# The front of a gated delta-rule kernel rebuilt: loads by column group, pair 0's decays on other engines, a new order of steps

## What was changed

- The packed weights of a pair lie by column group (q, k, v0, v1, two of z), and pair 0's are loaded in four transfers: k, q, v0 with v1, z. The constants are split: the identity first, the masks and the rest later; the level masks come as bytes instead of being cast from f32; `dt_bias` and `A_log` come in one load; the matrix of ones is set by GpSimd.
- The gates stand at the first places of the order. Pair 0's rows are made by eight matmuls (each gate column, broadcast, against the upper triangle) into two PSUM banks; VectorE forms pair 0's differences from there and ScalarE its own-token exponentials. Rows of pairs 1 to 7 still go through HBM.
- The conv order is k, q, v0, v1. The silu of k is a step of its own, as are those of q and of both values.
- The identity that each pair's inverse starts from (`t16`, `u16`) was copied by VectorE; now GpSimd copies it for pairs 0 and 1, and for pairs 2 to 7 it is loaded from HBM, in two transfers for each of the two tiles.
- PLACES is new for all steps of all pairs.

```diff
-CONV = ("k", "v0", "v1", "q")
+CONV = ("k", "q", "v0", "v1")
+SIL = {"k": 0, "v0": 1, "v1": 2}
...
-    ("fill", "k"): (1, 33, 152, 217, 394, 525, 656, 786), ("fill2", "k"): (2, 38, 159, 223, 398, 528, 659, 791),
-    ("eye", 1): (9, 18, 264, 401, 555, 640, 785, 895), ("tap3", "k"): (10, 48, 175, 245, 413, 549, 676, 810),
-    ("n16", 0): (99, 146, 323, 423, 540, 669, 802, 917), ("eye", 0): (100, 136, 308, 389, 511, 658, 726, 787),
-    ("n16", 1): (101, 171, 326, 427, 543, 686, 805, 920), ("w", 0): (103, 181, 331, 437, 546, 689, 807, 922),
...
+    ("gate", 0): (1,), ("fill", "k"): (2, 44, 161, 226, 381, 518, 659, 772), ("gate", 1): (3,),
+    ("siluk", 0): (16, 74, 191, 296, 462, 570, 707, 846), ("cap", 0): (17, 59, 93, 177, 344, 430, 604, 686),
+    ("w", 0): (71, 186, 332, 445, 552, 695, 814, 926), ("t", 0): (72, 192, 334, 452, 559, 711, 817, 929),
...
+        FIRST_ROWS = [X_BANK, R_BANK]
+
         @block.sync
         def _(sp):
+            def first_weights(c0, c1):
+                return sp.dma_start(wt[:, 0, c0:c1].rearrange("p c s k n -> p (c s k n)"),
+                                    wqkvz[:, 0, c0:c1].rearrange("p c s k n -> p (c s k n)"))
+
             sp.dma_start(xs[:], x.rearrange("(t p) d -> p t d", p=P)).then_inc(s_x, 16)
-            sp.dma_start(cst[:], c32).then_inc(s_cst, 16)
-
-            sp.dma_start(wt[:, 0, 0], wqkvz[:, 0]).then_inc(s_wt_first, 16)
+            sp.dma_start(cst[:, 0], c32[:, 0]).then_inc(s_ident, 16)
+            first_weights(COL["k"], COL["k"] + 1).then_inc(s_wt_k, 16)
+            sp.dma_start(wba_sb[:], wba.rearrange("(k p) n -> p k n", p=P)).then_inc(s_gatew, 16)
+            sp.dma_start(dta_sb[:], dta.partition_broadcast(P)).then_inc(s_gatew, 16)
             sp.dma_start(cw[:], convw).then_inc(s_cw, 16)
-            sp.dma_start(wt[:, 0, 1], wqkvz[:, 1]).then_inc(s_wt[0], 16)
-            sp.dma_start(wba_sb[:], wba.rearrange("(k p) n -> p k n", p=P)).then_inc(s_gatew, 16)
-            sp.dma_start(dtb_sb[:], dtb.partition_broadcast(P)).then_inc(s_gatew, 16)
-            sp.dma_start(alog_sb[:], alog.partition_broadcast(P)).then_inc(s_gatew, 16)
+            first_weights(COL["q"], COL["q"] + 1).then_inc(s_wt_q, 16)
+            sp.dma_start(cst[:, 1:5], c32[:, 1:5]).then_inc(s_cst, 16)
+            first_weights(COL["v0"], COL["v1"] + 1).then_inc(s_wt_v, 16)
+            sp.dma_start(eye[:], eye16[:, 0:2]).then_inc(s_eye, 16)
+            sp.dma_start(levm[:], lev).then_inc(s_lev, 16)
+            first_weights(COL["z"], GW // HD).then_inc(s_wt[0], 16)
...
             def load_rows(p):
-                need(sp, s_cap, p - 2, 2, 2)
-                need(sp, s_exb, p - 2, 1, 1)
+                if p > 2:
+                    need(sp, s_cap, p - 3, 2, 2)
+                    sp.wait_ge(s_exb, p)
...
+            load_weights(1)
+            sp.wait_ge(s_growc, 1)
+            sp.dma_start(rowsc, grows[:]).then_inc(s_growst, 16)
+            sp.wait_ge(s_growst, 16)
+            load_rows(1)
+            load_rows(2)
+            load_out_weights(0)
+            load_out_weights(1)
...
+            def start_inverse(p, which):
+
+                if p < 2:
+                    return
+                if which == 0:
+                    need(sp, s_xp, p - 2, 6, 6)
+                    need(sp, s_tup, p - 2, 6, 6)
+                    dst, ready = t16, s_tu
+                else:
+                    need(sp, s_y, p - 2, 4, 4)
+                    dst, ready = u16, s_ut
+                for b in range(2):
+                    sp.dma_start(dst[:, p % 2, 4 * b:4 * b + 4].rearrange("p m i -> p (m i)"),
+                                 eye16[:, 1:5].rearrange("p m i -> p (m i)")).then_inc(ready[p % 2], 16)
+
+            run({"weights": weights, "rows": rows, "owts": owts, "eye": start_inverse})
...
+                    for s in range(2):
+                        for v in range(2):
+                            for c in range(NT):
+                                at_col = (NT * v + c) * P
+                                mm = nc.tensor.matmul(FIRST_ROWS[s][:, at_col:at_col + P],
+                                                      scal[:, C_G, 2 * s + v, c:c + 1].to_broadcast([P, P]), upper,
+                                                      start=True, stop=True)
+                        mm.then_inc(s_first_rows, 1)
...
-            def silu_first(p, _):
+            def silu_keys(p, _):
 
                 table[0] = "silu"
-                need(act, s_tap, p, 24, 18)
-                a = sil[:, p % 2, 0]
-                nc.scalar.activation(a, a, ACT.Silu)
-
-            def silu(p, k):
+                need(act, s_tap, p, 24, 6)
+                a = sil[:, p % 2, :, 0]
+                nc.scalar.activation(a, a, ACT.Silu).then_inc(s_siluk, 1)
+
+            def silu_values(p, _):
+
                 table[0] = "silu"
-                if k == 0:
-
-                    a = sil[:, p % 2, 1]
-                    nc.scalar.activation(a, a, ACT.Silu).then_inc(s_silu, 1)
-                else:
-                    need(act, s_tap, p, 24, 24)
-                    need(act, s_kk, p - 2, 2, 2)
-                    need(act, s_qsq, p - 2, 1, 1)
-                    nc.scalar.activation(kq[:, p % 2, :, TOK:TOK + OWN], qraw[:], ACT.Silu).then_inc(s_silu, 1)
+                need(act, s_tap, p, 24, 24)
+                a = sil[:, p % 2, :, 1:3].rearrange("p s j t -> p s (j t)")
+                nc.scalar.activation(a, a, ACT.Silu).then_inc(s_siluv, 1)
+
+            def silu_queries(p, _):
+
+                table[0] = "silu"
+                need(act, s_tap, p, 24, 12)
+                need(act, s_kk, p - 2, 2, 2)
+                need(act, s_qsq, p - 2, 1, 1)
+                nc.scalar.activation(kq[:, p % 2, :, TOK:TOK + OWN], qraw[:], ACT.Silu).then_inc(s_siluq, 1)
...
+                if p == 0:
+                    act.wait_ge(s_first_cap, 2)
+                    for s in range(2):
+                        nc.scalar.activation(exb[:, 0, s], FIRST_ROWS[s][:, :].rearrange("p (v c i) -> p v c i", v=2, c=NT)[:, :, 1],
+                                             ACT.Exp).then_inc(s_exb, 1)
+                    return
+                act.wait_ge(s_row[p % 2], rows_loaded(p))
...
+            def cap(p, s):
+
+                if p > 0:
+                    return
+                dve.wait_ge(s_first_rows, s + 1)
+                dve.wait_ge(s_gcol, 1)
+                for n in range(4):
+                    v, c = n // 2, n % 2
+                    ins = nc.vector.tensor_scalar(ex[:, 0, s, v, c], FIRST_ROWS[s][:, n * P:(n + 1) * P], za[:, c, 2 * s + v:2 * s + v + 1], 0.0,
+                                                  ALU.subtract, ALU.min)
+                ins.then_inc(s_first_cap, 1)
...
-            def start_inverse(p, which):
-
-                if p == 0:
-                    dve.wait_ge(s_small, 48)
-                whole = eye[:, 0:4].unsqueeze(1).to_broadcast([P, 2, 4, P])
-                if which == 0:
-                    need(dve, s_xp, p - 2, 6, 6)
-                    need(dve, s_tup, p - 2, 6, 6)
-                    nc.vector.tensor_copy(t16[:, p % 2].rearrange("p (b m) i -> p b m i", b=2), whole).then_inc(s_tu, 1)
-                else:
-                    need(dve, s_y, p - 2, 4, 4)
-                    nc.vector.tensor_copy(u16[:, p % 2].rearrange("p (b m) i -> p b m i", b=2), whole).then_inc(s_ut, 1)
...
-            pool.wait_ge(s_small, 48)
-            nc.gpsimd.tensor_copy(levm[:].rearrange("p k i -> p (k i)"), levf).then_inc(s_levm, 1)
+            nc.gpsimd.memset(ones, 1.0).then_inc(s_bias, 1)
+
+            def first_identities(p, which):
+                if p >= 2:
+                    return
+                if p == 0:
+                    pool.wait_ge(s_eye, 16)
+                whole = eye[:, 1:2].to_broadcast([P, 8, P])
+                if which == 0:
+                    nc.gpsimd.tensor_copy(t16[:, p], whole).then_inc(s_first_t, 1)
+                else:
+                    nc.gpsimd.tensor_copy(u16[:, p], whole).then_inc(s_first_u, 1)
...
             def cap(p, s):
 
+                if p == 0:
+                    return
...
-        "wqkvz": at("W_qkvz").T.reshape(KT, P, HQK, GW).transpose(1, 2, 0, 3),
+        "wqkvz": at("W_qkvz").T.reshape(KT, P, NP, 2, GW // HD, HD).transpose(1, 2, 4, 3, 0, 5),
```

More of the change, by code:

```diff
@@ L68 @@
 PLACES = {
[10 rows of a table removed]
-    ("fill", "q"): (22, 60, 201, 277, 439, 578, 704, 835), ("gate", 1): (23,), ("gate", 2): (24,),
[7 rows of a table removed]
[L87 to L90, removed]
@@ L91 @@
-    ("kk", 0): (68, 124, 285, 371, 499, 637, 763, 893), ("rows", 0): (70, 187, 294, 372, 517, 681),
-    ("exp", 0): (74, 115, 274, 292, 520, 655, 778, 904), ("fill", "vt0"): (77, 89, 335, 377, 488, 630, 771, 935),
-    ("mask", 0): (81, 128, 293, 379, 510, 643, 773, 900), ("fill", "vt1"): (82, 92, 338, 381, 493, 634, 774, 984),
[40 rows of a table removed]
```

(138 more changed lines are left out.)

33 lines of the change are left out of this document (11 added, 22 removed), and 105 rows, old and new, of the table PLACES.

## The program it belongs to

```python
mixed_qkvz = jnp.einsum('bsd,od->bso', layernorm(x), W_qkvz)     # 16 heads of q, k; 32 of v, z; 128 wide
b, a       = jnp.einsum('bsd,od->bso', layernorm(x), W_ba)       # two gate columns per value head
qkv  = silu(causal_depthwise_conv(q, k, v, 4 taps))
beta = sigmoid(b);  g = -exp(A_log) * softplus(a + dt_bias)
q, k = rmsnorm(q) / sqrt(HD), rmsnorm(k) / sqrt(HD)              # per head
g = cumsum(g)                                                    # within a chunk
decay = where(tril, exp(g[:, None] - g[None, :]), 0)
M = where(stril, (beta * k) @ k.T * decay, 0)
T = inverse(I + M)                                               # lower triangular
v_new = T @ (beta * v) - (T @ (beta * k * exp(g))) @ state
out   = (q * exp(g)) @ state + ((q @ k.T) * decay) @ v_new
h = norm_w * rmsnorm(out) * silu(z);  attn = h @ W_out.T
x = x + layernorm(attn)
x = x + layernorm(mixture(layernorm(x)))    # 2 shared and 32 routed experts, 6 chosen per token
```

## Baseline

| | |
|---|---|
| time, median of 3 runs | 324.04 us (323.78 to 324.07) |
| the profiled execution's own time | 325.34 us |
| its span, on the slowest core | 323.5 us (other cores from 316.5 us) |
| TensorE busy | 269.7 us, 83% |
| VectorE busy | 211.9 us, 66% |
| ScalarE busy | 183.2 us, 57% |
| GpSimd busy | 156.6 us, 48% |
| conv and z projections on TensorE | 80.6 us |
| taps on VectorE | 58.4 us |
| decay differences on GpSimd | 48.5 us, 64 of 773 ns |

### One profiled run, no edit

One profiled execution on the slowest core, in us unless ns is written; L12 is line 12 of the kernel. 1 busy time (PEld: TensorE's weight loads), 2 busy tenths in 40 slices (PEclk: granted clock), 3 DMA queues, 4 the chain that ended last, 5 costly groups with the idle time before them and its releaser, 6 DMA issues. The chain is left out here.

```text
span 323.5 us, 6960 instructions; the slowest of 8 cores (316.5 to 323.5 us)
## 1 busy us (share of the span) xinstructions
PE 269.7 (83%) x2589; PEld 224.7 (69%) x2589; DVE 211.9 (66%) x468; ACT 183.2 (57%) x343; POOL 156.6 (48%) x176
## 2 busy tenths in 40 slices
PE   1545868778999899999989999997896763999994
PEld 0344646767867787888778778885785442999883
DVE  2046665689989789779969969987763224235701
ACT  2024679667798858956777887597544451222000
POOL 1010667565989516799896639567581210000000
PEclk9997699999999999999999999999999796799998
DMA  6770510782002920460070169120008960061000
GB/s 163 209 249 28 196 64 4 294 293 67 2 0 68 353 73 0 155 265 8 0 294 4 65 186 346 72 67 2 3 1 264 333 233 0 0 257 40 2 0 16
DMA packets 8697, 37.83 MB, mean 117 GB/s; under 512 B 2132, under 2 KB 3416, under 8 KB 7128
## 3 DMA queue, kind: packets, MB, share of 16 engines
q1 hardware_dynamic: 8664, 37.39, 33.9%
HBM read 37.20 MB, written 0.18 MB: 116 GB/s over the span
## 5 line engine op out<-in xcount | busy, mean ns | idle before, releaser
L522 PE MATMUL fill<-xT,wt 128*128 128x256 f32 (+2 forms) x384 | 80.6, 356 | 10.9 <-DVE sil L1018 7.0
L522 PEld LDWEIGHTS fill<-xT,wt 128*128 128x128 f32 x384 | 62.8, 203 | 20.7 <-DVE sil L1018 9.7
L1018 DVE SCALAR_TENSOR_TENSOR sil<-fill,cw,sil 128x255 f32<-128x255 f32 (+1 forms) x144 | 58.4, 470 | 17.0 <-ACT sil L784 16.7
L1271 POOL TENSOR_SCALAR ex<-grow,scal 128x128 f32<-128x128 f32 x64 | 48.5, 773 | 0.3 <-DMA grow<-rowsc 0.3
L1061 DVE CAST_PREDICATED t<-levm,x_bank 128x512 f16<-128x512 uint8 x48 | 34.0, 708 | 21.0 <-PE x_bank L597 18.5
L784 ACT ACTIVATE sil<-fill,cw 128x256 f32<-128x256 f32 x48 | 20.2, 471 | 32.5 <-PE fill L522 32.3
L880 ACT ACTIVATE x<-x_bank 128x512 f16<-128x512 f32 x40 | 23.8, 595 | 20.1 <-PE x_bank L575 19.9
L1072 DVE CAST_PREDICATED u<-levm,wt_bank 128x512 f16<-128x512 uint8 x48 | 33.7, 702 | 0.9 <-PE wt_bank L604 0.8
L575 PEld LDWEIGHTS x_bank<-t,n 128*128 128x128 f16 x384 | 16.6, 98 | 11.6 <-DVE t L1061 8.0
L575 PE MATMUL x_bank<-t,n 128*128 128x64 f16 x384 | 19.2, 193 | 5.2 <-DVE t L1061 5.2
L1307 POOL TENSOR_TENSOR qx<-cross,exb 128x512 f32<-128x512 f32 x16 | 20.7, 1302 | 0.0
(11 more groups left out here) (185 smaller groups left out, 615.6 us busy)
## 6 DMA issues: line engine op xcount, KB each, us to landing
wt<-wqkvz SPq DMA_DIRECT2D x7, 1536.0 KB, 7.8
w1s<-w SPq DMA_DIRECT2D x7, 768.0 KB, 9.9
wo<-wout SPq DMA_DIRECT2D x8, 512.0 KB, 9.6
grow<-rowsc SPq DMA_DIRECT2D x8, 512.0 KB, 4.2
wt<-w SPq DMA_DIRECT2D x1, 3072.0 KB, 15.5
wt<-wqkvz SPq DMA_DIRECT2D x2, 768.0 KB, 10.1
sil<-w SPq DMA_DIRECT2D x1, 1536.0 KB, 17.7
vtok<-w SPq DMA_DIRECT2D x1, 1024.0 KB, 7.2
```

The costliest lines, as they stand in the source:

```text
L522: mm = nc.tensor.matmul(dst[:, at_col:at_col + TOK - first], w[:, s, kt, c * HD:(c + 1) * HD], xT[:, kt, first:TOK], start=(kt == 0), stop ...
L1018: nc.vector.scalar_tensor_tensor(out=dst, in0=src, scalar=c, in1=dst, op0=ALU.mult, op1=ALU.add).then_inc(s_tap, 1)
L1271: ins = nc.gpsimd.tensor_scalar(ex[:, p % 2, s, v, c], grow[:, p % 2, s, v, c], scal[:, C_G, h, c:c + 1], 0.0, ALU.subtract, ALU.min)
```

## Measured

Change in run time: -2.5%.

The changed kernel takes 315.88 us (median of 4 runs, 314.94 to 316.62), the kernel before 323.91 us on the same chips: a ratio of 0.9753, 95% interval 0.9723 to 0.9784, so about 8.0 us less. The profiled execution has a span of 314.4 us on its slowest core (core 1 again) against 323.5 us.

A forecast was written before the change was run, and what follows sets the result against it. Waiting chains bound the front, TensorE the pipeline from 80 to 240 us. An inverse 24 us earlier, less 30.6 - 18 of displaced work and 2 added, gives about 9.5, plus 1 from filled gaps: 313.5 us, 306 to 320.5.

The forecast's parts named there:

- The front waits in chains, and its start decides: Front before pair 0's inverse: no engine full, TensorE idle 23.3 of the first 53.9 us; an earlier start saves time.
- The tokens release the first projection at about 9 us, and the gates come right behind: Start of the front: normalised tokens, not the weights, release the first projection at about 9 us, before 10.64; gates follow.
- VectorE sets the front, mostly by the taps, and the inverse starts at 30 us, 24 us earlier: Front: VectorE becomes the pace, mostly by the taps; pair 0's inverse starts at an estimated 30 us, 24 us earlier.
- By then 18 us of TensorE work is done against 30.6 us before, and 2 us are added: TensorE before pair 0's inverse: 18 us of work against 30.6, plus about 2 us of row matmuls, leaving about 9.5 us gained.
- The identity copies taken from VectorE give nothing: Pipeline: the sixteen copies lie mostly beside TensorE's pace (busy 151.17 of 160 us), so removing them was given no gain.
- The rest keeps its idle time but for 1 us: Behind the inverse's start: idle time unchanged, except that work moved behind fills gaps of the first inverse, worth 1 us.
- The rival: identities late in the load queue: Pairs 2 to 7: identities behind weight loads lose some 2 us per pair; with little front gain, 328 us; slower: 0.11.

## Review

### Why the prediction was right in sum, and where its steps were not

The forecast was 313.5 us, within 306 to 320.5 us; measured were 315.88 us, 8.0 us less than before. The direction, the place of the main saving and the way of counting it held; two terms of the sum were sized too large and nearly cancel, which is luck, and one step was wrong.

The main cause: the block inverse of pair 0 starts 19.6 us earlier (34.28 us after, 53.88 us before, slowest core), and 11.5 us of that come back as TensorE work that is no longer done ahead of it. What is saved is TensorE's idle time in the front: it was idle for 20.5 us ahead of that inverse before and for 14.0 us after (medians over the cores). From there to the last inverse it was idle for 14.0 us before and 13.6 us after, with about 10 us more work to do. In the new order this second half did not come by itself: with the identity copies put back on VectorE, at the places of the loads that had replaced them, TensorE was idle for 17.1 us in that stretch, and the kernel took 320.98 us, with the same early start. With only pair 0's rows sent through HBM again and their differences back on GpSimd, the idle time of the front was 21.6 us, and the kernel took 323.66 us, the time of before.

- **The front waits in chains, and its start decides.** Right. With the order of the first loads put back alone, the inverse started 4.8 us later (medians over the cores) and the span was 5.3 us longer; with the rows through HBM, 8.0 and 6.9 us. Where the order stayed, a delay of the front passed nearly whole to the end.
- **The tokens release the first projection at about 9 us, and the gates come right behind.** Not so: the gates' projection went first, at 9.03 us, and had last waited 1.52 us for the small load of `dt_bias` and `A_log`. The first projection of a pair started at 10.76 us, against 10.64 us before. (The 27.36 us that the prediction has as the start of the gates before is their first step on ScalarE; their projection on TensorE ran at 18.19 us.)
- **VectorE sets the front, mostly by the taps, and the inverse starts at 30 us, 24 us earlier.** Too early: 34.28 us, 19.6 us earlier. VectorE was busy for 18.4 of the 23.0 us from its first gate step to that start, so the pace was read nearly right. But the products of pair 0's second head waited 1.89 us for ScalarE's copy of those of the first, and the first step of the inverse 1.23 us for ScalarE's cast of N. The clock had a part as well: this core's granted clock fell to 0.52 just ahead of the start, and on core 7, which kept the full clock, the inverse started at 32.95 us. No run divides the 4.3 us among these.
- **By then 18 us of TensorE work is done against 30.6 us before, and 2 us are added.** 20.89 us were done, added matmuls included. TensorE was busy 11.5 us longer behind the start than before, where the sum put 14.6 us. This error and the one above nearly cancel: 24 - 14.6 + 1 = 10.4 us forecast, 19.6 - 11.5 + 1.0 = 9.1 us in the spans.
- **The identity copies taken from VectorE give nothing.** Wrong in this order, and the step that failed. It rested on TensorE's 151 busy of 160 us as the pace of the pipeline. But `t` and `u` are links between TensorE and VectorE, and a copy stands in VectorE's order ahead of them. With the copies back, TensorE's idle time from pair 0's inverse to the last grew from 13.6 to 17.1 us, and the kernel by 5.2 us. How much of this better places would save is open: the kernel before had the sixteen copies on VectorE and 14.0 us of idle time there.
- **The rest keeps its idle time but for 1 us.** The number came out (30.5 to 29.6 us, slowest core), the reason did not: the sum gave the copies nothing, so it would have been the same with the copies left on VectorE, and there only 2.8 us were gained. That the forecast came within 2.4 us is in part luck.
- **The rival: identities late in the load queue.** It did not happen in the new order: no core has a wait of VectorE for such a load. It is real in the old order: with all new means there, every core waited once, 1.9 to 5.0 us, TensorE's clock fell after the wait on six of the eight (0.79 or 0.89 over the 16 us around it), and the kernel took 325.82 us, against 321.18 us with the copies on VectorE. So the same move gained 5.2 us in one order and cost 5.0 us in the other. (The rival's 328 us lies 8 us under 324 + 6 x 2, so it still counts on most of the front's gain, and not on a front that gains little.)

The order of steps was thus no side matter. All new means in the old order bring the inverse only from 51.6 to 49.2 us (medians). What the order alone gives with the old means was not run, nor were the smaller parts by themselves (the masks as bytes, the silu of the keys as its own step). How much the new late order gives stays open too: a splice of the new front with the old late order took 331.92 us, but its seam and its exchanged conv steps are costs of their own.

### What to carry to other kernels

When a start is moved forward, count the work that was done ahead of it and now comes behind: here 11.5 of 19.6 us. Cut the trace at events and not at fixed times: in a window from 60 to 240 us the pipeline seemed to lose a third of its idle time, which had for the most part only moved ahead of the window. Parts of such a change do not add up: undone one at a time, the copies, the rows and the loads cost 5.2, 7.6 and 5.3 us, 18 us in all, of a gain of 8 us. The rows and the loads both lie in the chain ahead of the first inverse, and undoing either one brought TensorE's idle time there from 14.0 us to 21.6 and 18.8 us. A load that replaces a copy on a busy engine pays if it lands before its reader comes, as here in the new order; where it stood behind bulk loads it cost as much as it had gained. Look at the wait of its reader, and at what the clock does behind that wait, not at the load's own time.
